# Causal Taylor attention between two adapter layers: q masked by head instead of k, and score matmuls of 512 columns

### What is the reference?

```python
x = x + 0.5 * ffn(layernorm(x))       # x: (32, 256, 128)
x = x + attention(layernorm(x))
x = x + 0.5 * ffn(layernorm(x))

def mole(x, W, b, A, B, R):           # E = 3 experts of rank 8
    gates = softmax(x @ R)
    z = einsum('bsd,edr->ebsr', x, A) * gates
    return x @ W + b + (1 / 8) * einsum('ebsr,erh->bsh', z, B)
ffn = lambda x: mole(relu(mole(x, W1, b1, ...)), W2, b2, ...)   # 128 -> 512 -> 128

# attention: 16 heads, q and k of 16, v of 8; taylor_exp(q).taylor_exp(k) = 1 + s + s*s/2, s = q.k/4
A = tril(1 + s + s * s / 2)
y = (A @ v) / A.sum(-1)
return y @ Wo
```

### What was edited?

q is multiplied by the parity mask instead of k, so that the two heads of a pair stand beside each other as moving columns against the same weights. The scores of a sequence come in three parts of four banks each: parts 0 and 1 are the first 128 keys of each half of the heads (12 matmuls of 512 columns), part 2 is the last 128 keys of both halves (24 matmuls of 256). There are 6 squares of 1,024 elements per sequence instead of 8 of 768, and 6 masks instead of 8. The number of products for v is as before.

```diff
-        def scores(b, j):
-            half, parity = j // 2, j % 2
-            for kt, n0, c0 in ((0, 0, 0), (1, P, LEN)):
-                keys, queries = slice(half * LEN + kt * P, half * LEN + (kt + 1) * P), slice(half * LEN + n0, (half + 1) * LEN)
-                for part, (k, q) in enumerate(((m.kh, m.qh), (m.kh, m.ql), (m.kl, m.qh))):
+        def scores(b, part):
+            first_keys = part < 2
+            halves = (part,) if first_keys else (0, 1)
+            for product, (k, q) in enumerate(((m.kh, m.qh), (m.kh, m.ql), (m.kl, m.qh))):
+                for half in halves:
                     for i in range(4):
                         rows = slice(32 * i, 32 * i + 32)
-                        last = mm(self.score_bank(b, j, i)[:, c0:c0 + LEN - n0], k[rows, b, parity, keys], q[rows, b, queries],
-                                  kt == 0 and part == 0, kt == 1 and part == 2, tile_position=(32 * i, 0))
+                        keys = slice(half * LEN + (0 if first_keys else P), half * LEN + (P if first_keys else LEN))
+                        out = self.score_bank(b, part, i) if first_keys else self.score_bank(b, part, i)[:, half * LEN:(half + 1) * LEN]
+                        last = mm(out, k[rows, b, keys], q[rows, b, half, :, (0 if first_keys else P):LEN],
+                                  product == 0 and half == halves[0], product == 2, tile_position=(32 * i, 0))
             last.then_inc(self.s_ps, 1)
```

```diff
-        def q_rest(b):
-            e.tensor_tensor(m.ql[:, b, :], self.bank("q", b), m.qh[:, b, :], ALU.subtract).then_inc(self.q_rest, 1)
+        def q_hi(b, parity):
+            e.tensor_scalar(m.qh[:, b, :, parity, :], self.q_bank(b), m.parity[:, parity:parity + 1], None,
+                            ALU.mult).then_inc(self.q_hi_dve, 1)
+
+        def q_rest(b, parity):
+            e.scalar_tensor_tensor(out=m.ql[:, b, :, parity, :], in0=self.q_bank(b), scalar=m.parity[:, parity:parity + 1],
+                                   in1=m.qh[:, b, :, parity, :], op0=ALU.mult, op1=ALU.subtract).then_inc(self.q_rest, 1)
+
+        def k_rest(b):
+            e.tensor_tensor(m.kl[:, b, :], self.bank("k", b), m.kh[:, b, :], ALU.subtract).then_inc(self.k_rest, 1)
```

```diff
-        def square(b, p):
-            e.activation(m.G[:, b % 2, p, :, 0:SW], self.score_pair(b, p), ACT.Square, bias=1.0,
+        def square(b, part, pair):
+            e.activation(self.squared(b, part, pair), self.score_pair(b, part, pair), ACT.Square, bias=1.0,
                          scale=0.25 / (WS * WS)).then_inc(self.squares, 1)
```

The hand-written orders of all engines and the PSUM banks are new as well. In the first feed-forward all four residuals go through ScalarE and GpSimd (before, two of them were VectorE's). Copies of v are shared out differently. In the second feed-forward the rounds of gates change, so that no round has two second layers:

```diff
-        ff2 = FeedForward(nc, ctx, "ff2", m, [[(1, 0), (1, 1)], [(2, 0), (1, 2)], [(1, 3)], [(2, 1), (2, 2)], [(2, 3)]], {
+        ff2 = FeedForward(nc, ctx, "ff2", m, [[(1, 0), (1, 1)], [(2, 0), (1, 2)], [(2, 1), (1, 3)], [(2, 2)], [(2, 3)]], {
```

More of the change, by code:

```diff
@@ L407, in v_bank, with q_bank, score_bank, score_pair @@
         return self.bank("v", b)[:, 0:LEN].rearrange("p (t h c) -> p t h c", h=NH, c=HD)
[L409 to L414, removed]
+    def q_bank(self, b):
+        return self.bank("q", b).rearrange("p (g n) -> p g n", n=LEN)
+    def score_bank(self, b, part, i):
+        return self.m.ps[:, self.banks["scores"][b][part][i // 2] + i % 2, :]
+    def score_pair(self, b, part, pair):
+        first = self.banks["scores"][b][part][pair]
+        return self.m.ps[:, first:first + 2, :].rearrange("p i n -> p (i n)")
+    def squared(self, b, part, pair):
+        if part < 2:
+            return self.m.G[:, b % 2, part, 2 * pair:2 * pair + 2, :, :].rearrange("p i e n -> p (i e n)")
+        return self.m.Glast[:, b % 2, 2 * pair:2 * pair + 2, :, :, :].rearrange("p i g e n -> p (i g e n)")
     def ytok_bank(self, b):
@@ L566, in scores, with head_sums @@
+                        last = mm(out, k[rows, b, keys], q[rows, b, half, :, (0 if first_keys else P):LEN],
+                                  product == 0 and half == halves[0], product == 2, tile_position=(32 * i, 0))
             last.then_inc(self.s_ps, 1)
-        def head_sums(b, j):
-            out = self.bank("sums", b, j // 2)
-            for kt, n0, c0 in ((0, 0, 0), (1, P, LEN)):
+        def head_sums(b, half, parity):
+            out = self.bank("sums", b, half)
+            for kt in range(2):
@@ L571, in head_sums @@
                 for i in range(4):
[L572 to L575, removed]
+                    v = m.vf[:, b % 2, kt, 4 * half + i, :, :].rearrange("p r c -> p (r c)")
@@ L576, in head_sums @@
+                    g = m.Glast[:, b % 2, i, half, parity, :] if kt else m.G[:, b % 2, half, i, parity, :]
+                    last = mm(out[32 * i:32 * i + 32, kt * P:LEN], v[:, 32 * parity:32 * parity + 32], g,
+                              kt == 0 and parity == 0, kt == 1 and parity == 1, tile_position=(0, 32 * i))
             last.then_inc(self.sums_ps, 1)
@@ L609, with program, part @@
     pass
-def program(nc, x, first, stack1, second, stack2, attention, out):
+def program(nc, inputs, out):
     with ExitStack() as ctx:
         m = Memory()
+        ends = [0]
+        def part(pattern, **sizes):
+            first_word = ends[-1]
+            ends.append(first_word + math.prod(sizes.values()))
+            return inputs[first_word:ends[-1]].rearrange(pattern, **sizes)
+        x = part("(s p n) -> s p n", s=BATCH, p=P, n=ST * D)
+        first = part("(p n) -> p n", p=P, n=FW + HID)
+        stack1 = part("(p n) -> p n", p=SK, n=HID)
+        second = part("(p c n) -> p c n", p=P, c=HC, n=SW2)
+        stack2 = part("(p n) -> p n", p=SK, n=D)
+        attention = part("(p n) -> p n", p=P, n=AW)
         def sb(name, shape, dt):
@@ L763, in _ @@
             f1.rstd(1)
-            value_ones()
             pool.wait_ge(ff1.variance, 3)
             f1.rstd(2)
+            pool.wait_ge(zeros, 2)
+            value_pads()
             pool.wait_ge(ff1.variance, 4)
             f1.rstd(3)
-            value_pads()
+            value_ones()
+            pool.wait_ge(ff1.y_read, 1)
+            f1.residual(0)
             pool.wait_ge(att.variance, 1)
             a.rstd(0)
-            triangle()
-            pool.wait_ge(ff1.y_read, 1)
+            pool.wait_ge(ff1.y_read, 2)
             f1.residual(1)
@@ L776, in _ @@
             a.rstd(1)
[L777 to L781, removed]
-            f1.residual(2)
[L783 to L787, removed]
+            pool.wait_ge(ff1.y_read, 3)
+            f1.residual(2)
+            pool.wait_ge(ff1.y_read, 4)
+            f1.residual(3)
@@ L788, in _ @@
             pool.wait_ge(att.variance, 3)
             a.rstd(2)
[L790 to L794, removed]
+            pool.wait_ge(att.squares, 2)
+            a.mask(0, 2, 0)
+            pool.wait_ge(att.squares, 4)
+            a.mask(0, 1, 0)
+            a.mask(0, 2, 1)
+            pool.wait_ge(att.squares, 5)
+            a.mask(0, 0, 1)
+            pool.wait_ge(att.squares, 6)
@@ L810, in _ @@
[L810 to L819, removed]
+            triangle()
+            a.mask(0, 1, 1)
+            pool.wait_ge(att.squares, 8)
+            a.mask(1, 2, 1)
+            pool.wait_ge(att.squares, 10)
+            a.mask(1, 0, 1)
@@ L820, in _ @@
+            a.mask(1, 0, 0)
+            a.mask(1, 2, 0)
+            pool.wait_ge(att.squares, 12)
+            a.mask(1, 1, 1)
+            a.mask(1, 1, 0)
+            pool.wait_ge(att.squares, 14)
+            a.mask(2, 2, 1)
+            pool.wait_ge(att.squares, 16)
+            a.mask(2, 0, 1)
+            a.mask(2, 0, 0)
+            a.mask(2, 2, 0)
             pool.wait_ge(ff2.variance, 1)
             f2.rstd(0)
-            pool.wait_ge(att.squares, 28)
-            a.mask(3, 5)
-            pool.wait_ge(att.squares, 29)
@@ L825, in _ @@
-            a.mask(3, 2)
+            pool.wait_ge(att.squares, 18)
+            a.mask(2, 1, 1)
+            pool.wait_ge(att.squares, 19)
+            a.mask(3, 2, 1)
+            a.mask(2, 1, 0)
+            pool.wait_ge(att.squares, 20)
+            a.mask(3, 2, 0)
             pool.wait_ge(ff2.variance, 2)
             f2.rstd(1)
[L828 to L832, removed]
@@ L833, in _ @@
-            a.mask(3, 6)
-            pool.wait_ge(att.squares, 32)
-            a.mask(3, 7)
+            pool.wait_ge(att.squares, 22)
+            a.mask(3, 1, 0)
+            a.mask(3, 1, 1)
+            pool.wait_ge(att.squares, 23)
+            a.mask(3, 0, 1)
+            pool.wait_ge(att.squares, 24)
+            a.mask(3, 0, 0)
             pool.wait_ge(ff2.variance, 3)
@@ L840, in _ @@
             pool.wait_ge(ff2.y_read, 1)
-            f2.residual(0)
-            pool.wait_ge(ff2.y_read, 2)
-            f2.residual(1)
+            f2.residual(2)
         @block.vector
@@ L1104, in _ @@
             f2.logits(4)
+            dve.wait_ge(ff2.y_ps, 1)
+            f2.residual(1)
             dve.wait_ge(ff2.exps, 5)
             f2.gates(4)
-            dve.wait_ge(ff2.y_ps, 3)
-            f2.residual(2)
+            dve.wait_ge(ff2.y_ps, 2)
```

(251 more changed lines are left out.)

729 lines of the change are left out of this document (307 added, 422 removed), and 4 rows, old and new, of the table att.

### What does the profiler show before the change?

How to read it: one execution, slowest core, us unless ns; L and a number is a source line. 1 busy time by engine, 2 the same in 40 slices (tenths; PEclk the granted TensorE clock), 3 DMA queues, 4 the chain that set the end, 5 groups by cost and what they waited for, 6 DMA issues and landing times.

```text
span 90.1 us, 3034 instructions; the slowest of 8 cores (89.5 to 91.1 us)
## 1 busy us (share of the span) xinstructions
PE 79.6 (88%) x1255; PEld 61.4 (68%) x1255; DVE 72.2 (80%) x258; ACT 62.9 (70%) x128; POOL 34.7 (39%) x69
## 2 busy tenths in 40 slices
PE   4959999999899599879799999997999999999450
PEld 1327878998797365658486768666678999999310
DVE  4458999899999969897976399488689999868860
ACT  6756579765989989999799799978242824764320
POOL 5343305005032369769022999539603020000330
PEclk9999999999999999999999999999999999999975
DMA  1799200000000000000000000000000000000113
GB/s 24 125 253 273 104 4 7 0 0 0 0 11 0 0 0 7 4 7 0 0 0 7 0 7 0 7 0 4 7 0 0 0 7 0 0 0 0 58 59 116
DMA packets 1965, 2.46 MB, mean 27 GB/s; under 512 B 224, under 2 KB 1600, under 8 KB 1952
## 3 DMA queue, kind: packets, MB, share of 16 engines
q1 hardware_dynamic: 1952, 2.28, 9.5%
HBM read 1.76 MB, written 0.52 MB: 25 GB/s over the span
## 4 chain that ended last, share of the span: by engine, by line
PE 46%; DVE 34%; ACT 9%; DMA 3%; issue 2%; POOL 2%
PE ps L518 26%; PE ps L297 14%; DVE hl L247 4%; DVE xn_sb L98 4%; DVE kl L434 3%; DMA x_sb<-x 3%; DVE ff_zs_sb L237 2%; ACT xn_sb L108 2%; PE ps L301 2%; ACT G L489 2%; ACT hh L273 2%; POOL ff_rs L117 2%; DVE ff_bn L82 2%; DVE att_bn L82 1%; DVE ff_zs_sb L240 1%
## 5 line engine op out<-in xcount | busy, mean ns | idle before, releaser
L489 ACT ACTIVATE G<-ps 128x768 f32<-128x768 f32 x32 | 24.4, 811 | 2.1 <-PE ps L518 1.7
L508 POOL TENSOR_SCALAR_AFFINE_SELECT G<-G 128x512 f32<-128x512 f32 x32 | 19.7, 645 | 9.6 <-ACT G L489 9.4
L117 POOL TENSOR_TENSOR ff_rs<-ff_ve,neg_half 128x2 f32<-128x2 f32 x8 | 6.1, 756 | 16.2 <-DVE ff_ve L90 16.2
L518 PE MATMUL ps<-G,vf 128*32 128x256 f32 (+1 forms) x256 | 12.3, 329 | 0.0
L247 DVE SCALAR_TENSOR_TENSOR hl<-ps,hh 128x512 f16<-128x512 f32 x16 | 10.6, 684 | 0.9 <-ACT hh L273 0.7
L273 ACT ACTIVATE hh<-ps 128x512 f16<-128x512 f32 x16 | 8.8, 595 | 2.8 <-PE ps L297 2.6
L297 PE MATMUL ps<-w2h,hh 128*128 128x155 f16 x64 | 10.1, 231 | 0.1
L297 PE MATMUL ps<-w2l,hh 128*128 128x155 f16 x64 | 10.1, 231 | 0.0
L518 PEld LDWEIGHTS ps<-G,vf 128*32 128x32 f32 x256 | 7.2, 109 | 3.7 <-POOL G L508 0.5
L518 PE MATMUL ps<-qh,kh 32*128 32x256 f16 (+1 forms) x128 | 8.2, 246 | 1.0 <-DVE kl L434 0.2
L288 POOL TENSOR_TENSOR x_sb<-x_sb,y_sb 128x256 f32<-128x256 f32 x4 | 3.0, 744 | 14.9 <-ACT y_sb L276 14.9
(11 more groups left out here) (131 smaller groups left out, 209.5 us busy)
## 6 DMA issues: line engine op xcount, KB each, us to landing
x_sb<-x SPq DMA_DIRECT2D x4, 128.0 KB, 3.9
out_x<-x_sb SPq DMA_DIRECT2D x4, 128.0 KB, 2.1
aw_in<-attention SPq DMA_DIRECT2D x1, 384.0 KB, 5.7
second_in<-second SPq DMA_DIRECT2D x1, 310.0 KB, 5.2
stack_in<-stack SPq DMA_DIRECT2D x1, 192.0 KB, 4.9
first_in<-first SPq DMA_DIRECT2D x1, 141.5 KB, 4.6
first_in<-first SPq DMA_DIRECT2D x1, 128.0 KB, 5.0
stack_in<-stack SPq DMA_DIRECT2D x1, 48.0 KB, 5.3
```

Source lines behind the costliest of these rows:

```text
L117: e.tensor_tensor(self.rs[:, s, :], self.ve[:, s, :], self.m.neg_half[:, :], ALU.pow).then_inc(self.rstd, 1)
L489: e.activation(m.G[:, b % 2, p, :, 0:SW], self.score_pair(b, p), ACT.Square, bias=1.0, scale=0.25 / (WS * WS)).then_inc(self.squares, 1)
L508: e.affine_select(out=g, in_=g, compare_op=ALU.is_ge, fill=0.0, base=0, pattern=[[0, SP], [1, P]], channel_multiplier=-1).then_inc(self.ma ...
L518: return e.matmul(out, lhsT, rhs, start=start, stop=stop, skip_group_check=True, **kw)
```

### What were the times without the change?

| | |
|---|---|
| median of 3 runs | 92.52 us (92.17 to 92.75) |
| the profiled execution | 92.92 us; span of the slowest core 91.1 us, of all cores 89.5 to 91.1 us |
| busy TensorE (PE) | 79.6 us, 88% |
| busy VectorE (DVE) | 72.2 us, 80% |
| busy ScalarE (ACT) | 62.9 us, 70% |
| busy GpSimd (POOL) | 34.7 us, 39% |
| the chain that ended last | PE 46%, DVE 34%, ACT 9%, DMA 3% |

### Faster or slower?

Run time went down by 1.6%.

The changed kernel takes 91.18 us (median of 6 runs, 91.01 to 91.41) where the kernel before took 92.64 us in 6 runs beside it: ratio 0.9839, interval 0.9807 to 0.9871. The profiled execution took 91.41 us, its slowest core spans 89.7 us, and all cores lie between 89.1 and 89.7 us; before, one core took 91.1 us and the others 89.5 to 90.2. (A ratio leaves out executions that were disturbed on one die or took over 1.5% more than the kernel's fastest, a median of times does not, so the two need not agree.)

The account below looks back on a forecast made before the run. It took TensorE to bound the middle of attention, ScalarE next, and VectorE the end. Gains of 0.4 + 0.7 + 0.2 + 0.5 = 1.8 us took 92.5 to 90.7 us, range 89.2 to 92.7.

Parts of the forecast that it names:

- TensorE's term: Middle of attention: half the matmuls over unchanged columns, 16 score groups become 12, saving about 0.4 us at group edges.
- ScalarE's term: Attention's squares: 24 passes of about 1.03 us replace 32 of 0.811, 1.3 us less, of which 0.7 us counted.
- The strongest way to the other side: Start of each sequence's scores: TensorE waits for split q and full banks, 0.6 us for each of four, making 94.0 us.
- VectorE's 0.2 us: VectorE loses two feed-forward residuals and some copies, while splitting q costs what splitting k did: 0.2 us gained.
- The end, 0.5 us: VectorE's chain at the end: one item in that gate round saves some 0.8 us, an inserted residual takes part back.
- first three terms: Gains forecast for TensorE's score matmuls (0.4 us), ScalarE's squares (0.7 us) and VectorE's residuals and copies (0.2 us).

### Why was the prediction right in its number and wrong in most of its terms?

The prediction gave 90.7 us and a range of 89.2 to 92.7; measured were 91.18 us, 1.46 us less than before, ratio 0.9839 (0.9807 to 0.9871), where 1.8 us had been forecast.

**The main cause lies in the last 8 us, in two parts, neither of which is the new form of the scores.** With one residual of sequence 0 moved from GpSimd to VectorE in the old kernel, and nothing of attention touched, the time fell to 91.28 us (four executions), next to 91.18 us for the whole change.

First, the kernel before ran this residual on GpSimd just when VectorE made the last gates but one, and VectorE's operation took 0.88 us instead of 0.35. With the residual moved, the stretch from the first logits to the last residual fell from 77.5 to 77.0 us, as under the whole change.

Second, the kernel before has a last load of 16 KB of code that comes late. In the traced execution it fell into the last store of one core: that core waited 2.6 us for its stores and took 91.1 us, while the others waited 1.5 to 1.8 us and took at most 90.2. On four others it came after the last instruction. With one wait of TensorE taken out of the old kernel, and the residual left on GpSimd, the load stood at 83 to 85 us on all cores and the ratio was 0.9935 (0.9894 to 0.9976), about 0.6 us. With the residual moved and one idle wait put back, the load was late again on six cores, one core waited 2.9 us, and a gain of 0.7% was left (0.9929, 0.9878 to 0.9981). The times say the same. In the changed kernel and five others, whose traces have the last load at 78 to 86 us on every core, the time was 1.7 to 1.8 us above the slowest core's span in all 38 executions that count. In the kernel before it was 2.3 to 2.7 us above it in half of 12, and in the other half one core was longer than the rest. The Trainium skill's "Runtime: NRT & Kernel Launch", section "Instruction fetch mechanics", says that engines refill their code in blocks of 16 KiB, at a cost mostly hidden. The size agrees with the traces (16 KB a load); the cost was not hidden at the end of this program, where the slowest core is the time.

**TensorE's term, 0.4 us for fewer and longer matmuls.** That the columns set the pace was right: a part takes 0.76 us with 12 matmuls and 0.77 with 24. Put back to the old number of matmuls and of ScalarE passes, the changed kernel lost 0.20 us in its stretch, and took 91.48 us instead of 91.18, for this term and the next together. The prediction did not look at code loads at all. The changed kernel has 8 where the kernel before had up to 10, and the last one stands at 78 us. But with the old counts there were 10 again, the last at 84 to 85 us, and no core waited longer for its stores. So the fewer matmuls were not needed for that part of the gain; which of the new orders moved the last load was not tried.

**ScalarE's term, 0.7 us.** The size of a pass was right (1,031 ns, forecast 1.03 us). The step that failed is that 0.7 us of 1.3 would count. The squares now begin at 32.45 us where they began at 28.49 (core 3); on TensorE the new order has the whole first feed-forward ahead of the first score matmul, where before 16 of its matmuls came behind it, and the first part needs q split for both parities. From there to attention's last normalisation it takes 3.9 us less than before, and that comes at the same place: 59.1 us behind the first logits before, 59.2 after. Up to there the change gave nothing. How the late start divides among the order and the split of q was not tried. The strongest way to the other side, a wait of 0.6 us of TensorE at the start of each sequence's scores and 94.0 us, did not come: its waits just before score matmuls are 0.55 us in all, 0.96 before.

**VectorE's 0.2 us** for moved residuals and copies did not show: VectorE is busy for 72.5 us, 72.2 before.

**The end, 0.5 us, for gate rounds without two second layers.** Behind attention the stretch shrank by 0.6 us, so the size was nearly right. Its reason was half right. The prediction read the pair of gates as 1.8 us of arithmetic, but 0.53 us of it was the collision with GpSimd, in plain sight as 0.88 us against 0.35 for the same operation. The new rounds themselves are worth 0.44 us of stretch in the changed order: with the old rounds put back the changed kernel took 91.69 us. In the old order they were worth less than nothing: the whole new end put into the old kernel took 92.95 us, with a stretch of 78.7 us.

**The balance** of the stretch: -0.53 us for the collision, -0.44 for the rounds, -0.20 for the counts, and -0.5 in all, so the other orders and banks cost about 0.6 us. That last figure is a difference; the orders alone weren't tried. What stays open too is why the late load came at 83, 85 or 88 us or after the end on different cores of one run, but at nearly the same time on all of them with one wait less. Its price is known only roughly: 0.9 us is what the stretch leaves of the 1.46, and taking out the wait alone gave 0.6 (0.2 to 1.0).

The range held. That the sum came out near is luck: two gains that it didn't have (0.5 us of collision, 0.6 to 0.9 us of the late code load) stood in for the 1.3 us of its first three terms.

### What carries over to other kernels?

Before an engine's stretch is costed, compare each operation in it with the same operation elsewhere in the trace: one that takes twice as long may have a neighbour that slows it, and moving the neighbour can be worth as much as a rewrite. Where one core of eight is a microsecond longer than the rest, look at its last waits and at what the DMA queues carry there, code loads among them, but also at when its first load landed. One instruction more or less can move such a load into a store or out of it, and then measures as a gain of whatever else was changed. To part the two, compare cores by a stretch that begins behind the first loads and ends ahead of the last stores.

### What did the runs show of the hardware?

- A VectorE operation of 0.35 us took 0.88 us when it began 0.14 us after a GpSimd operation of 0.80 us, on all eight cores; with that one moved it took 0.35 us.
- A code load is one packet of 16 KB that takes 0.9 to 1.4 us. On core 3 of the kernel before it came at 88 us, in the last store; the store's last nine packets began as it ended, and the wait for the stores was 2.6 us, where the other cores waited 1.5 to 1.8. In another kernel, with one idle wait more, it was 2.9.
- Taking one wait out of TensorE's instructions moved the last code load from 83 to 92 us, different on each core, to 83 to 85 us on all eight.
- Four row strips with 512 columns each start 0.21 to 0.23 us apart, twice the spacing of 256 columns (0.11 to 0.12), at a granted clock of 1.00 of full speed: between 256 and 512 columns no cost of its own per matmul shows.
- From the first logits to the last residual, 77 us of hand-ordered work, the eight cores of a run agree within 0.2 us, most within 0.1. The first logits differ more, by 0.6 us among the cores of the kernel before and by 2.0 us in one execution of another kernel, whose late core spans 91.7 us.
